# Attention scores as three 64-row products, one half of a head's keys in the array's upper rows and the other in its lower rows

### What does this kernel compute?

```
q = (zn @ Wq).reshape(b, Nz, H, Dh).transpose(0, 2, 1, 3)
kv_in = jnp.concatenate([xn, zn], axis=1)
k = (kv_in @ Wk).reshape(b, F, H, Dh).transpose(0, 2, 1, 3)
v = (kv_in @ Wv).reshape(b, F, H, Dh).transpose(0, 2, 1, 3)
sim = jnp.einsum('bhqd,bhfd->bhqf', q * scale, k)
alphas = jax.nn.softmax(sim, axis=-1)
out = jnp.einsum('bhqf,bhfd->bhqd', alphas, v)
return out.transpose(0, 2, 1, 3).reshape(b, Nz, H * Dh) @ Wout
```

### What does the change do?

K2 now holds both parts of the first 512 keys of a head in its upper 64 rows and both parts of the other 512 in its lower 64. The four copies that fill it move the same bytes. A step makes six products of 64 rows by 512 columns: query high by key high, query high by key low, query low by key high, and each for the two halves of the keys in turn, into two PSUM banks. The product of the two low parts is no longer made. Q2 stays as it is, with the queries in both halves.

```diff
-            K2 = [[sb(f"K2{i}{j}", [P, KEYS], F32R) for j in range(2)] for i in range(2)]
+            K2 = [[sb(f"K2{i}{j}", [P, 2, S], F32R) for j in range(2)] for i in range(2)]
...
                         for j in range(2):
-                            for part in range(2):
-                                half = (part + j) % 2
-                                sp.dma_start(K2[p % 2][j][half * DH:(half + 1) * DH, :].bitcast(F32),
-                                             kHL[j * DH:(j + 1) * DH, part, :].bitcast(F32)).then_inc(arrived, 16)
+                            for c in range(2):
+                                sp.dma_start(K2[p % 2][j][c * DH:(c + 1) * DH, :, :].bitcast(F32),
+                                             kHL[j * DH:(j + 1) * DH, :, c * S:(c + 1) * S].bitcast(F32)
+                                             ).then_inc(arrived, 16)
...
-                        for c in range(2):
-                            for part in range(2):
-                                mm = pe.matmul(ps[:, 2 * (t % 2) + c, :], Q2[p % 2][j][:, part, q * P:(q + 1) * P],
-                                               K2[p % 2][j][:, c * 512:(c + 1) * 512], start=part == 0, stop=part == 1)
+                        parts = ((0, 0), (0, 1), (1, 0))
+                        for n, (i, k) in enumerate(parts):
+                            for c in range(2):
+                                rows = slice(c * DH, (c + 1) * DH)
+                                mm = pe.matmul(ps[:, 2 * (t % 2) + c, :], Q2[p % 2][j][rows, i, q * P:(q + 1) * P],
+                                               K2[p % 2][j][rows, k, :], start=n == 0, stop=n == len(parts) - 1)
                         mm.then_inc(s_ps, 1)
```

### Where does the old version spend its time?

How to read it: one execution, slowest core, us unless ns; L and a number is a source line. 1 busy time by engine, 2 the same in 40 slices (tenths; PEclk the granted TensorE clock), 3 DMA queues, 4 the chain that set the end, 5 groups by cost and what they waited for, 6 DMA issues and landing times. The chain is left out here.

```text
span 1411.2 us, 23515 instructions
## 1 busy us (share of the span) xinstructions
PE 1228.0 (87%) x6826; PEld 1055.9 (75%) x6827; DVE 939.0 (67%) x1653; ACT 732.4 (52%) x1376; POOL 445.3 (32%) x393
## 2 busy tenths in 40 slices
PE   6987599999922899999998999999884899999993
PEld 4566488888821688878887888888774789999993
DVE  5668566666639388728882788388846667767771
ACT  2115366666613366626771667267610666666661
POOL 0001222222210155405550556055500344444441
PEclk9995699999975899999999999999975899999997
DMA  8403776667432334303431233124046622222222
GB/s 301 181 8 112 262 252 232 237 232 237 145 142 112 97 91 108 101 3 70 97 107 27 60 90 104 47 65 97 20 154 280 210 38 37 37 37 37 35 36 75
DMA packets 52334, 162.64 MB, mean 115 GB/s; under 512 B 6832, under 2 KB 25008, under 8 KB 43536
## 3 DMA queue, kind: packets, MB, share of 16 engines
q1 hardware_dynamic: 42048, 145.27, 32.6%
q0 software_dynamic: 9792, 16.52, 5.9%
q10 hardware_dynamic: 432, 0.01, 0.0%
HBM read 105.29 MB, written 23.99 MB: 92 GB/s over the span
## 5 line engine op out<-in xcount | busy, mean ns | idle before, releaser
L1449 POOL TENSOR_TENSOR p_Pr<-p_Pr,p_rden 128x1024 f32<-128x1024 f32 x128 | 242.3, 1894 | 360.0 <-DVE p_rden L1387 360.0
L769 PE MATMUL ps<-e_Ws,e_xT 128*128 128x342 f32 (+1 forms) x1488 | 309.0, 357 | 3.9 <-DVE e_xT L901 3.9
L769 PEld LDWEIGHTS ps<-e_Ws,e_xT 128*128 128x128 f32 x1488 | 250.2, 192 | 24.4 <-issue 4.6
L1345 ACT CAST p_Ph<-ps 128x512 fp32r<-128x512 f32 x256 | 138.3, 591 | 122.3 <-PE ps L1274 122.0
L1395 DVE TENSOR_TENSOR p_Pl<-ps,p_Ph 128x512 fp32r<-128x512 f32 x256 | 164.2, 684 | 23.4 <-ACT p_Ph L1345 23.1
L1382 DVE TENSOR_REDUCE p_nmax<-ps 128x1 f32<-128x1024 f32 x128 | 155.2, 1213 | 16.8 <-PE ps L1265 16.8
L907 DVE TENSOR_TENSOR e_act<-e_act,ps 128x342 f32<-128x342 f32 (+1 forms) x124 | 71.6, 577 | 116.7 <-PE ps L769 111.4
L1337 ACT ACTIVATE p_Pr<-ps,p_nmax 128x1024 f32<-128x1024 f32 x128 | 144.2, 1126 | 6.7 <-DVE p_nmax L1382 6.4
L1265 PE MATMUL ps<-p_K,p_Q 128*128 128x512 f32 x512 | 144.6, 404 | 2.3 <-DMA p_Q<-p_qHL 2.3
L1274 PE MATMUL ps<-const,p_Pr 128*128 128x128 f32 x1024 | 136.1, 275 | 11.0 <-POOL p_Pr L1449 8.3
L1274 PEld LDWEIGHTS ps<-const,p_Pr 128*128 128x128 f32 x1024 | 116.5, 140 | 39.0 <-DVE p_Pl L1395 18.6
(11 more groups left out here) (185 smaller groups left out, 1863.0 us busy)
## 6 DMA issues: line engine op xcount, KB each, us to landing
e_W<-in_We SPq DMA_DIRECT2D x46, 1024.0 KB, 5.4
W_all<-in_We SPq DMA_DIRECT2D x8, 2136.0 KB, 14.2
p_K<-p_kHL SPq DMA_DIRECT2D x64, 256.0 KB, 4.4
p_Q<-p_qHL SPq DMA_DIRECT2D x64, 256.0 KB, 4.2
W_down<-in_We SPq DMA_DIRECT2D x1, 8192.0 KB, 24.3
kv_in<-kv_t SPq DMA_DIRECT2D x3, 2048.0 KB, 10.4
normed<-t_XN SPq DMA_DIRECT2D x8, 512.0 KB, 6.5
X<-in_x SPq DMA_DIRECT2D x1, 2048.0 KB, 12.3
```

What stands on the lines that cost most here:

```text
L769: mm = pe.matmul(out, lhs(i, k), rhs(j, k), start=start and m == 0, stop=stop and m == len(parts) - 1)
L1345: act.copy(Ph[(t // 2) % 2][:, 4 * g:4 * g + 4, (t % 2) * P:(t % 2 + 1) * P], ps[:, BTA + g, :].rearrange("p (c q) -> p c q", q=P)).then_i ...
L1449: pool.tensor_tensor(Pr[t % 3][:], Pr[t % 3][:], rden[:, t:t + 1].broadcast_to([P, KEYS]), ALU.mult).then_inc(s_norm, 1)
```

### How long did it take before?

| what | value |
|---|---|
| time, median of 3 runs | 1408.92 us (1408.71 to 1409.5) |
| the profiled execution: time, span | 1413.02 us, 1411.2 us |
| PE busy in the span | 1228.0 us (87%) |
| DVE, ACT, POOL busy | 939.0 (67%), 732.4 (52%), 445.3 us (32%) |
| score products (L1265), 512 | 144.6 us, mean 404 ns |
| transposes (L1274), 1024 | 136.1 us, mean 275 ns |
| products with the values (L1284), 512 + 512 | 131.5 and 126.4 us |
| first and last score product start | 480.6 and 1014.4 us |

### What was predicted before the run?

TensorE was taken to bound the attention stage: one slot of 0.23 us saved a step, 0.46 us a pair over 45 pairs, gives 21 us at most; two thirds kept, 14 us, makes 1395 us, range 1385 to 1459 us.

### Faster or slower?

New time over old: 1.0092, so slower.

The changed kernel takes 1424.26 us (median of 5 runs, 1422.37 to 1425.72) against 1409.5 us (median of 5 runs, 1408.71 to 1415.18), so the medians are 14.8 us apart. The ratio estimated over all these runs is 1.0092 of the time before, 95% interval 1.007 to 1.0115, some 13 us. Its profiled execution has a span of 1423.9 us.

What follows compares the result with a forecast made beforehand.

Steps and rivals of the forecast that it cites:

- TensorE sets the pace in this stage: Attention stage: TensorE is busy all 7.00 us of two neighbouring stretches, while VectorE has 5.74 and 5.92 us of work.
- the upper and the lower product run at the same time: Score products: the condition on which the whole gain hangs; no row of the profile before has such a pair.
- the copies stay off the path: Copies that fill K2: they move the same bytes and do not hold up the kernel.
- three slots of 0.23 us replace four: 0.23 us a step, 0.46 us a pair: Scores of a step, if products overlap: over 45 pairs with a projection, 21 us saved at most.
- the likeliest case, 1395 us: Whole kernel: upper and lower products overlap and 14 us are gained; faster was given 0.50.
- overlap, with the array empty at entry and exit: Scores of a step: entering and leaving half height costs 0.34 against 0.23 us gained; about 14 us slower, 1423 us; a fifth.
- The bound itself: Entry and exit of half height: record of 0.40 us against 0.23 us spacing, so up to 0.17 us twice a step.
- Keeping two thirds of 21 us for the waits of other engines: Attention stage: engines behind TensorE have only about 1.1 us in 7 to spare, so 14 us of the gain remain.
- The strongest way to the other side: Scores: six products run one after another, adding 0.46 us a step, 59 us over 128 steps less slack; near 1457 us.

### Why was the prediction wrong?

Main cause: the score products do overlap in pairs, but a step's scores stand between products of full height (128 rows), and going to half height (64 rows) and back costs TensorE 0.38 us a step in a dense stretch, against the 0.23 us that the saved slot gives (a slot is the distance between the starts of neighbouring products). A pair of steps with a projection goes from 6.90 to 7.18 us, and the kernel from 1409.5 to 1424.26 us.

- That TensorE sets the pace in this stage was right. It is busy all of the 7.00 us of a stretch in both kernels, and from the first to the last score product it is idle for 26.9 us before and 27.2 us after. With three full-height products a step in place of the six, which has the three slots without a change of height, a pair of steps with a projection fell by 0.48 us, to 6.42 us, and the kernel to 0.9928 of before.
- That the upper and the lower product run at the same time was right. Each upper product starts together with its lower one, a pair takes no longer than one full-height product (0.23 us from the second pair of a step to the third), and 768 products cover 123.4 us where 512 covered 144.6. The Trainium skill says so on its page TensorE: Matmul & The Clock Gate, The mechanism; the trace agrees.
- That the copies stay off the path was right. With the new layout and its copies but the four full-height products of before, the kernel took 1409.41 us, 0.9997 of before.
- The step that failed is "three slots of 0.23 us replace four: 0.23 us a step, 0.46 us a pair", taken as the whole account of the likeliest case, 1395 us. It leaves out the way in and out. In place of 0.23 us gained a step, the traces show 0.14 us lost (7.18 less 6.90 us a pair). A pair of steps is 0.76 us longer than with three full-height products a step, and that is 0.38 us for one way in and out.
- The prediction did hold this case and gave it a fifth: overlap, with the array empty at entry and exit, 0.34 us a step against 0.23 gained, 1423 us. The mechanism and size were about right there (0.38 us measured), and the weight was wrong. The bound itself, the 0.40 us of a record less the 0.23 us between starts, stood in the profile of before. In part the size is luck, for the cost has another make-up: at a change neighbouring records still overlap by 0.07 us, against 0.16 to 0.24 before, and the first slot behind the change is longer (0.34 us from the first pair of scores to the second, against 0.23). That 1423 us came so near to 1424.26 is luck too: 0.14 us in each of 128 steps would be 18 us, and from the first to the last score product it was 11.2 us.
- The Trainium skill's page TensorEngine Tiling (Array Packing), Key Properties, says that changing the tiling mode drains the engine. The trace agrees as far as it goes: the first weight load behind a change begins with its product, after 0.36 us of idle time, where it began 0.23 us ahead of it before. That the array is wholly empty is not shown, since the records overlap by 0.07 us and their ends are modelled.
- A test of that cause: one more small product of 128 rows amid the six raised the time to 1465.8 us, the same product with 64 rows to 1434.07 us. The 33 us between them are 128 passes out of half height and back.
- Keeping two thirds of 21 us for the waits of other engines, 14 us, was also a little too much. With the three slots and no change of height the gain was 10 to 11 us (0.9928, 95% interval 0.9908 to 0.9947), since TensorE's waits for the copied queries (2.3 to 6.0 us) and for GpSimd's scaling (8.3 to 15.0 us) grew.
- The strongest way to the other side, six products one after another and 1457 us, didn't happen: the scores hold TensorE for 0.89 us, not for six slots of 0.23.

### What carries over to other kernels?

Packing two half-height products side by side pays by the length of an unbroken run of them: here one run of three pairs saved one slot of 0.23 us and paid 0.38 us to get in and out. Count the changes of height in TensorE's order of work first. A first estimate for one of them is the length of a product's record less the distance between starts in a dense stretch, which gave 0.34 us for the way in and out here, against 0.38 measured. If the full-height form can do the work in one slot of 0.23 us more, leave it; two slots more, 0.46 us, would be above the 0.38 us of the way in and out, and that case wasn't run. To win something, gather more half-height work between two changes, which wasn't tried here.

### What did the runs show of the hardware?

- Half the height hardly shortens a product or a load: a product of 64 rows by 512 columns has a median record of 394 ns, one of 128 rows 396 ns before; a weight load of 64 rows has 185 ns, one of 128 rows 188 ns.
- The cost of a change of height shows in the records of other lines. Busy shares hide it: TensorE was 87% busy in the span before and after. It shows in the idle time of the weight loads with no releaser, and in longer distances between starts (transposes to scores 0.79 to 1.03 us) while the transposes' own records hardly changed (275 and 278 ns on average).
- Two half-height products that start together take one full-height slot, 0.23 us, but the first slot behind a change of height is longer (0.34 us for scores behind the product with the values, 0.23 before), and records at a change overlap by 0.07 us instead of 0.16 to 0.24.
- A small half-height product of 64 columns, whose record begins together with the next pair's, still costs 0.12 us a step (0.89 to 1.01 us); behind it the last two products of the step start 0.11 us apart instead of together.
